# Dense mixture of experts: gates loaded from DRAM into every partition, instead of spread by TensorE

### What is the reference?

```python
scores = einsum('bne,ex->bnx', x, Wg) + bg           # x: normalised tokens
topk_vals, topk_idx = top_k(scores, 2)
gates = softmax(topk_vals)
h = gelu(einsum('bne,xeh->bnxh', x, W1) + b1)        # every expert, every token
expert_out = einsum('bnxh,xhe->bnxe', h, W2) + b2
combine = einsum('bnk,bnkx->bnx', gates, one_hot(topk_idx, 8))
t = t + einsum('bnx,bnxe->bne', combine, expert_out)
```

### Which lines change?

In the decay stage the gates of an image are transposed by TensorE, copied by ScalarE and written to DRAM as rows of an expert; to have them in time, the logits move from slot (3, 2) to (3, 0), the weights of the gates from (3, 3) to (3, 1). In the dense mixture each pair of experts has its gate rows loaded by DMA into all 128 partitions, and VectorE weighs with them from SBUF. The two PSUM banks of `e_ps_g` go to `e_ps_h`. VectorE makes the high parts of even units and ScalarE of odd ones; GpSimd makes three low parts in four and VectorE the fourth. The bias product of the second layer is now a 32-bit one over 128 rows, eight of which aren't zero. The code for the gated variant, which this program doesn't call here, is dropped.

```diff
-        ring_h, ring_a, lag = 4, 6, 4
-    RING, STAGING = 4, 2
+LAG = 5
+RING_H, RING, RING_HI = 6, 6, 6
+        g_pad = sb("e_g_pad", [P, 2, HALF])
+        g_wide = sb("e_g_wide", [P, PAIRS, PER_PAIR, HALF])
-        ps_h = ps(pre + "_ps_h", [P, ring_h, per_unit, HALF])
-        ps_g = ps(pre + "_ps_g", [P, 2, HALF])
+        ps_h = ps("e_ps_h", [P, RING_H, HALF])
...
+        def by_vector(u):
+            return u % 4 == 3
+        def low_part(eng, subtract, b, u):
+            wait_high(eng, b, u)
+            subtract(act_lo[:, u % RING_HI], act_buf[:, u % RING], act_hi[:, u % RING_HI], ALU.subtract
+                     ).then_inc(lo_fourth if by_vector(u) else lo_others, 1)
...
+            def load_gate_rows(image, k):
+                positive(sp, y_ready, number(image, k) - 1)
+                sp.dma_start(g_pad[0:E, k], gates_dram[ds(image * E, E), k * HALF:(k + 1) * HALF]
+                             ).then_inc(g_rows_in[k], 16)
+            def load_gates(image, k, p):
+                positive(sp, weighed, (number(image, k) - 1) * UNITS + (p + 1) * PER_PAIR)
+                cols = slice(k * HALF, (k + 1) * HALF)
+                for i in range(2):
+                    one = gates_dram[ds(image * E + 2 * p + i, 1), cols]
+                    sp.dma_start(g_wide[:, p, i], one.broadcast_to([P, HALF])).then_inc(g_in[p], 16)
+                    sp.dma_start(g_wide[i * rest:(i + 1) * rest, p, 2], one.broadcast_to([rest, HALF])
+                                 ).then_inc(g_in[p], 16)
...
             def weigh(image, k, u):
-                nc.vector.tensor_tensor(act_buf[:, u % RING], act_buf[:, u % RING],
-                                        ps_g[:, (u // units_of_gate) % 2], ALU.mult).then_inc(weighed, 1)
+                if u % PER_PAIR == 0:
+                    dve.wait_ge(g_in[p], 64 * (b + 1))
+                nc.vector.tensor_tensor(act_buf[:, u % RING], act_buf[:, u % RING], g_wide[:, p, u % PER_PAIR],
+                                        ALU.mult).then_inc(weighed, 1)
...
             # VectorE, for each unit
                     weigh(image, k, u)
-                        late(image, k, u, HIGH_DELAY, high)
+                    late(image, k, u, 1, high)     # even units
+                    late(image, k, u, 3, low)      # every fourth unit
-                    if u == GATES_AT - 1 and after(image, k):
-                        lay_gates(*after(image, k))
-                    if GATES_AT <= u < GATES_AT + 3 and after(image, k):
-                        split_gates(*after(image, k), u - GATES_AT)
...
             # TensorE, for each unit
                     unit(image, k, u)
-                    if not gated:
-                        spread_gates(image, k, u)
-                    late(image, k, u, lag, second)
-                    if u == GATES_AT and after(image, k):
-                        turn_gates(*after(image, k))
+                    late(image, k, u, LAG, second)
...
-                    mm(y, b2_rows[:], g_rows[:, k], start=False, stop=True, skip_group_check=True
+                    mm(y, b2_pad[:], g_pad[:, k], start=False, stop=True, skip_group_check=True
...
-FIN3 = {"x20": (1, 2), "x21": (1, 3), "logits": (3, 2)}
+FIN3 = {"x20": (1, 2), "x21": (1, 3), "logits": (3, 0), "gt": (3, 3)}
...
+                    sp.dma_start(gates_dram[ds((n - 1) * E, E)].rearrange("e (t p) -> (e t) p", p=P), g_rows[:]
+                                 ).then_inc(gates_sent, 16)
...
-                    if (a, c) == (3, 3) and finish:
+                    if (a, c) == (3, 1) and finish:
                         gate_weights(n)
...
+                if name == "gt":
+                    wait_apart(pe, gates_done, n, passed)
+                    nc.tensor.transpose(ps_x[0:E * TILES, 0:P], g_now[:].rearrange("p e t -> p (e t)"), ident[:]
+                                        ).then_inc(x_ready, 1)
```

More of the change, by code:

```diff
@@ L1672, with mixture_stage @@
 BT = HALF // P
-SET_UP = {True: 3 + E + 4, False: 3 + 2 * E + 4}
-G_ROWS = 3 * E
-def mixture_stage(nc, T, xT_dram, gates, ident, W1, b1, W2, b2, gated, out=None):
+PAIRS = E // 2
+PER_PAIR = 3
+UNITS = PAIRS * PER_PAIR
+LAG = 5
+RING_H, RING, RING_HI = 6, 6, 6
+STAGING = 2
+def mixture_stage(nc, T, xT_dram, gates_dram, ident, W1, b1, W2, b2, out):
     hidden = W2.shape[1]
     rest = hidden - P
[L1689 to L1695, removed]
-        ring_h, ring_a, lag = 4, 6, 4
[L1697 to L1703, removed]
-    RING, STAGING = 4, 2
+    NEXT_X_AT = UNITS - 3
@@ L1706, in mixture_stage @@
     with ExitStack() as ctx:
         sb, ps, sem = allocator(nc, ctx)
[L1708 to L1713, removed]
@@ L1742, in mixture_stage @@
[L1742 to L1752, removed]
@@ L1766, in mixture_stage @@
-        t_added = sem(pre + "_t_added")
-        t_copied = sem(pre + "_t_copied")
-        out_sent = [sem(f"{pre}_out_sent{k}") for k in range(2)]
+        w1_in = sb("e_w1_in", [P, STAGING, PER_PAIR, P])
+        w2_in = sb("e_w2_in", [P, STAGING, PER_PAIR, C])
+        w1_hi, w1_lo = [sb(f"e_w1_{part}", [P, UNITS, P], F32R) for part in ("hi", "lo")]
+        w2_hi, w2_lo = [sb(f"e_w2_{part}", [P, UNITS, C], F32R) for part in ("hi", "lo")]
+        bias_in = sb("e_bias_in", [UNITS, P])
+        bias = sb("e_bias", [P, UNITS])
@@ new lines, in mixture_stage @@
+        b2_pad = sb("e_b2_pad", [P, C])
+        g_pad = sb("e_g_pad", [P, 2, HALF])
+        g_wide = sb("e_g_wide", [P, PAIRS, PER_PAIR, HALF])
+        xb = sb("e_xb", [P, 2, HALF])
+        x_hi = sb("e_x_hi", [P, 2, HALF], F32R)
+        x_lo = sb("e_x_lo", [P, 2, HALF], F32R)
+        act_buf = sb("e_act", [P, RING, HALF])
+        act_hi = sb("e_act_hi", [P, RING_HI, HALF], F32R)
+        act_lo = sb("e_act_lo", [P, RING_HI, HALF], F32R)
+        total = sb("e_total", [P, 2, HALF])
+        t_copy = sb("e_t_copy", [P, 2, HALF])
@@ new lines, in mixture_stage @@
+        ps_h = ps("e_ps_h", [P, RING_H, HALF])
+        ps_y = ps("e_ps_y", [P, 2, HALF])
+        w_in = [sem(f"e_w_in{k}") for k in range(STAGING)]
+        w_hi_done = sem("e_w_hi_done")
+        w_lo_done = sem("e_w_lo_done")
+        bias_loaded = sem("e_bias_loaded")
+        bias_turned = sem("e_bias_turned")
+        bias_ready = sem("e_bias_ready")
+        pads_zero = sem("e_pads_zero")
+        b2_loaded = sem("e_b2_loaded")
+        g_in = [sem(f"e_g_in{p}") for p in range(PAIRS)]
+        g_rows_in = [sem(f"e_g_rows_in{k}") for k in range(2)]
@@ new lines, in mixture_stage @@
+        x_in = [sem(f"e_x_in{k}") for k in range(2)]
+        x_hi_done = sem("e_x_hi_done")
+        x_lo_done = sem("e_x_lo_done")
+        h_ready = sem("e_h_ready")
+        a_ready = sem("e_a_ready")
+        weighed = sem("e_weighed")
+        hi_even = sem("e_hi_even")
+        hi_odd = sem("e_hi_odd")
+        lo_fourth = sem("e_lo_fourth")
+        lo_others = sem("e_lo_others")
+        y_used = sem("e_y_used")
+        y_ready = sem("e_y_ready")
+        y_copied = sem("e_y_copied")
@@ L1770, in positive @@
+        t_copied = sem("e_t_copied")
+        out_sent = [sem(f"e_out_sent{k}") for k in range(2)]
         def positive(eng, s, value):
@@ L1806, in late, with wait_low, wait_high @@
             elif before(image, k):
-                step(*before(image, k), n_units + u - delay)
+                step(*before(image, k), UNITS + u - delay)
         def tail(delay, step):
-            for u in range(n_units - delay, n_units):
+            for u in range(UNITS - delay, UNITS):
                 step(IMAGES - 1, 1, u)
-        def bias_column(u, t):
-            at = 4 * (u // 2) + 2 * t + u % 2 if gated else u
-            return slice(at, at + 1)
+        def by_vector(u):
+            return u % 4 == 3
+        def wait_low(eng, b, u):
+            if u < 0:
+                b, u = b - 1, u + UNITS
+            if isinstance(b, int) and b < 0:
+                return
+            if by_vector(u):
+                eng.wait_ge(lo_fourth, b * (UNITS // 4) + u // 4 + 1)
+            else:
+                eng.wait_ge(lo_others, b * (UNITS - UNITS // 4) + u - u // 4 + 1)
+        def wait_high(eng, b, u):
+            eng.wait_ge(hi_odd if u % 2 else hi_even, b * (UNITS // 2) + u // 2 + 1)
         def high_part(eng, copy, image, k, u):
-            at = number(image, k) * n_units + u
-            positive(eng, y_used, at - ring_a + 1)
+            at = number(image, k) * UNITS + u
+            positive(eng, y_used, at - RING_HI + 1)
             eng.wait_ge(weighed, at + 1)
-            copy(act_hi[:, u % ring_a], act_buf[:, u % RING]).then_inc(hi_done, 1)
+            copy(act_hi[:, u % RING_HI], act_buf[:, u % RING]).then_inc(hi_odd if u % 2 else hi_even, 1)
+        def low_part(eng, subtract, b, u):
+            wait_high(eng, b, u)
+            subtract(act_lo[:, u % RING_HI], act_buf[:, u % RING], act_hi[:, u % RING_HI], ALU.subtract
+                     ).then_inc(lo_fourth if by_vector(u) else lo_others, 1)
```

(189 more changed lines are left out.)

159 lines of the change are left out of this document (36 added, 123 removed).

### What does the profiler show before the change?

How to read it: one execution, slowest core, us unless ns; L and a number is a source line. 1 busy time by engine, 2 the same in 40 slices (tenths; PEclk the granted TensorE clock), 3 DMA queues, 4 the chain that set the end, 5 groups by cost and what they waited for, 6 DMA issues and landing times. The chain is left out here.

```text
span 5238.1 us, 82309 instructions
## 1 busy us (share of the span) xinstructions
PE 4222.8 (81%) x25898; PEld 2127.4 (41%) x25898; DVE 3279.8 (63%) x7600; ACT 2110.1 (40%) x3100; POOL 1790.6 (34%) x1949
## 2 busy tenths in 40 slices
PE   1448988888888888888839982777878787999999
PEld 0122333323223333333217861444444454666665
DVE  6838877767777777777726655434444345666665
ACT  1014555544554554455537760222222223333333
POOL 0300022121212111122135552554444543666665
PEclk9968999889889998899969995888888887999999
DMA  2951111111011111111013320000000000000000
GB/s 89 384 179 24 24 32 33 32 33 32 19 23 33 29 27 33 32 32 32 10 51 103 105 91 12 21 25 22 22 20 21 24 17 29 21 20 20 20 20 20
DMA packets 133001, 237.98 MB, mean 45 GB/s; under 512 B 27632, under 2 KB 32952, under 8 KB 132600
## 3 DMA queue, kind: packets, MB, share of 16 engines
q1 hardware_dynamic: 115736, 200.51, 14.2%
q0 software_dynamic: 16384, 33.59, 2.3%
q10 hardware_dynamic: 576, 0.02, 0.0%
HBM read 89.74 MB, written 144.31 MB: 45 GB/s over the span
## 5 line engine op out<-in xcount | busy, mean ns | idle before, releaser
L920 DVE TENSOR_REDUCE b_halfmax<-b_ps_m 128x1 f32<-128x512 f32 x2048 | 1344.1, 685 | 517.1 <-PE b_ps_m L1185 321.8
L1153 ACT ACTIVATE b_probs<-b_ps_s 128x1024 f32<-128x1024 f32 x1024 | 995.4, 1019 | 857.2 <-PE b_ps_s L1197 632.0
L1185 PE MATMUL b_ps_m<-b_ks,b_qs 96*128 96x512 bf16 x2048 | 847.0, 414 | 339.3 <-DVE b_halfmax L920 293.7
L1212 PE MATMUL b_ps_o<-b_probs,b_vs 128*32 128x256 f32 x8192 | 694.7, 418 | 9.8 <-ACT b_probs L1153 9.0
L1197 PE MATMUL b_ps_s<-b_qs,b_ks 99*128 99x512 bf16 x2048 | 646.4, 399 | 7.2 <-ACT b_probs L1153 4.5
L1895 POOL TENSOR_TENSOR e_act_lo<-e_act,e_act_hi 128x512 fp32r<-128x512 f32 x384 | 519.0, 1352 | 350.7 <-DVE e_act_hi L1824 350.7
L1185 PEld LDWEIGHTS b_ps_m<-b_ks,b_qs 96*128 96x128 bf16 x2048 | 204.0, 100 | 1003.3 <-DVE b_halfmax L920 793.2
L2089 ACT ACTIVATE e_act<-e_ps_h,e_bias 128x512 f32<-128x512 f32 x384 | 263.7, 687 | 519.1 <-PE e_ps_h L2143 519.0
L1992 DVE TENSOR_TENSOR e_act<-e_act,e_ps_g 128x512 f32<-128x512 f32 x384 | 262.8, 685 | 292.0 <-ACT e_act L2089 289.2
L1212 PEld LDWEIGHTS b_ps_o<-b_probs,b_vs 128*32 128x32 f32 x8192 | 173.2, 112 | 318.5 <-issue 259.0
L1197 PEld LDWEIGHTS b_ps_s<-b_qs,b_ks 99*128 99x128 bf16 x2048 | 205.0, 101 | 213.7 <-issue 46.4
(11 more groups left out here) (430 smaller groups left out, 7381.3 us busy)
## 6 DMA issues: line engine op xcount, KB each, us to landing
slots_out<-nothing SPq DMA_DIRECT2D x17, 4096.0 KB, 29.9
b_qs<-b_q_parts SPq DMA_DIRECT2D x96, 256.0 KB, 9.1
c_xin<-slots_in SPq DMA_DIRECT2D x71, 256.0 KB, 2.6
slots_out<-c_y_out SPq DMA_DIRECT2D x71, 256.0 KB, 2.0
b_q_parts<-b_qparts SPq DMA_DIRECT2D x16, 768.0 KB, 3.6
a_x<-in_x_dram SPq DMA_DIRECT2D x8, 1024.0 KB, 10.0
normalised_t<-d_xT SPq DMA_DIRECT2D x16, 512.0 KB
e_xb<-normalised_t SPq DMA_DIRECT2D x32, 256.0 KB, 2.9
```

What stands on the lines that cost most here:

```text
L920: nc.vector.tensor_reduce(half_max[:, kv, u // 2, u % 2:u % 2 + 1], ps_m[:, u % 2, :], AX.X, ALU.max).then_inc(m_free, 1)
L1153: nc.scalar.activation(probs[:, s % 2, pair * 2 * HALF:(pair + 1) * 2 * HALF], ps_s[:, pair, :], ACT.Exp).then_inc(exp_done, 1)
L1185: nc.tensor.matmul(ps_m[:, u % 2, :], qs[0:STACK, buffer, h * PX + qt * P:h * PX + qt * P + P], ks[0:STACK, buffer, kv * PX + half * HALF: ...
L1212: last = nc.tensor.matmul(ps_o[32 * j:32 * j + 32, cols], vs[:, parity, tt, g // 2, :], probs[:, s % 2, j * HALF:(j + 1) * HALF][:, cols], ...
```

### How long did it take before?

| | |
|---|---|
| median of 3 runs | 5236.43 us |
| time of the profiled execution | 5239.85 us |
| its span in the profile | 5238.1 us |
| PE busy | 4222.8 us (81%) |
| DVE busy | 3279.8 us (63%) |
| ACT busy | 2110.1 us (40%) |
| POOL busy | 1790.6 us (34%) |
| chain that ended last: PE | 16% |
| mean DMA rate | 45 GB/s |

### Did it help?

The kernel now needs 0.75% more time.

The changed kernel takes 5279.84 us (median of 10 runs, 5273.61 to 5288.16), the kernel before 5239.34 us (median of 10): a ratio of 1.0075, with a 95% interval of 1.0064 to 1.0086. It is slower by 40 us. Its profiled execution has a span of 5275.8 us against 5238.1.

The account below looks back on a forecast made before the run. The dense mixture was to be bound by the path VectorE and GpSimd share, 21.5 us a block, 688 us instead of 838, saving 150 us; with 10 us added in the decay stage, 5095 us was predicted, range 5010 to 5160 us.

Parts of the forecast that it names:

- TensorE would be freed: Dense mixture: without the gate-spreading product, TensorE alone would save about 238 us and need some 600 us, 18.8 us a block.
- VectorE and GpSimd share a path: Dense mixture: VectorE operations with two SBUF operands and GpSimd's subtractions share a path, predicted to need 21.8 us a block.
- the half microsecond for which a VectorE operation holds it: Dense mixture: each of 16 two-SBUF-operand VectorE operations a block holds the shared path about 0.53 us, 8.5 us together.
- 21.8 us of work on the path: Dense mixture, per block: GpSimd subtractions 11.5 us, two-SBUF-operand VectorE operations 8.5 us, casts 1.8 us; taken as 21.5 us.
- a single pair of rows: Dense mixture before: VectorE's 0.68 us low part of x beside GpSimd's 1.68 us subtraction, 0.40 us lost in 0.53 us overlap.
- The 10 us added for the decay stage: Decay stage: gate work moving to the middle of the state chain was estimated to add 10 us.
- The way named for a slower end: Dense mixture: gate loads at no more than 105 GB/s take 30 us a block, +122 us, 5360 us; slower had chance 0.04.

### Why was the prediction wrong?

Forecast were 5095 us, a gain of about 140; measured were 5279.84, a loss of 40. Two things make the outcome. The dense mixture gained nothing, because the weighing's second operand went from PSUM to SBUF and made VectorE and GpSimd take turns: a block stayed at 26.25 us (26.24 before). And the decay stage grew by 46 us, because the gate work left a stretch in which VectorE waits anyway; that alone gives the sign. With the gate work back in its old slots and the rest of the change kept (the transpose, copy and write of the gates in another slot, one image late), the kernel took 5229.74 us against 5277.01 for the changed kernel on the same chip, 0.9988 of the kernel before.

- That TensorE would be freed was right. Without the product that spreads a gate, its units follow each other in 1.37 us instead of 2.01 where nothing holds them, and it lost its place as the limit: its busy share of the stage fell from 100% to about 80%.
- That VectorE and GpSimd share a path was right, and so was the half microsecond for which a VectorE operation holds it: the forecast put 0.53 us; a weighing that began beside a subtraction of GpSimd ended 0.57 us after that had ended, and a subtraction on VectorE 0.54 us after its rival. The first step that failed is what was made of it: 21.8 us of work on the path were added up and taken, "with some overlap", as 21.5 us a block. Such a sum is the time of a block only if the path is never idle and nothing else waits. Each engine waits for the other's whole operation: weighings went from 685 to 884 ns, GpSimd's subtractions from 1352 to 1504, and VectorE's subtractions took 1754 ns. An operation that waits keeps back those behind it in VectorE's program: a split of x, 0.68 us long, began at 4822.11 us, when a subtraction of 1.74 us before it was over. TensorE waited 86.2 us for the split of x and 77.2 us for low parts made by VectorE, 5.1 us a block. The block took 4.7 us more than the forecast.
- A part of these 4.7 us is a term that the forecast didn't have, TensorE's clock: its times for TensorE came from rows at a granted clock of 1.00, and over the stage it was 0.93, with stretches behind a wait in which products follow each other every 0.42 us and not every 0.23. The same code of the mixture took 26.1 us a block at 0.93 in one run and 25.6 us at 0.97 in another; no run took the clock and the waits apart.
- That the operand is the cause, and not the loads or the new rings, was shown from both sides. With the second operand read from PSUM, and all loads, rings and shares of the changed kernel kept, a block took 21.6 us instead of 26.25, TensorE waited 4.2 us in all for VectorE's low parts instead of 77.2, and the kernel took 5129.55 us, 0.9854 of the kernel before. With the second operand of the old kernel's weighing taken from SBUF and nothing else changed, a block grew from 26.24 to 27.3 us and the kernel to 1.0077.
- The rule for this is on a page: the Trainium skill, "SBUF — State Buffer", section "Who interferes with whom", says that a VectorE instruction with two SBUF inputs contends with a GpSimd instruction that reads SBUF, and that whoever issues first keeps the shared pair for the whole instruction while the other fully blocks. By it, the trace agrees: 0.57 and 0.54 us from the end of one to the end of the other. The prediction had a single pair of rows, in which VectorE's operation came first and GpSimd's lost 0.40 us in 0.53 us of overlap, and it still allowed for some overlap.
- The 10 us added for the decay stage was the second step that failed; it measured 46. The prediction saw that the gate work would go into the middle of the state chain, but not that it left a stretch with nothing else for VectorE to do. Before, from the start of an item's scores to their masking VectorE had 4.46 us, of which the gate work filled 3.1; now it sits idle for 4.86 us there, and the gate work puts off the next masking in slot (3, 0), which began 0.21 us after the start of the state's update, to 2.66 us. The 46 us are 3.0 us an image, about the length of the gate work. The move alone, in the old kernel, gave 5284.44 us, 1.0156 of the kernel before, with no transpose and no write.
- The way named for a slower end, loads of gates at no more than 105 GB/s, wasn't the one. In the stage the DMA moved about 140 GB/s, and VectorE waited 5.2 us for gates in all.

What stays open: what VectorE waits for in that stretch. The profile calls the releaser "remote". It records the score products of one item as over at 3911.43 us and their first reader as starting at 3915.52, so they may take longer than their modelled ends; no run took that wait away.

### What carries over to other kernels?

Before an operand goes from PSUM to SBUF to relieve TensorE, count the VectorE operations that will then read two operands from SBUF, and the casts (513 ns on the mean before, 1022 ns when every weighing beside them read SBUF twice), and put each in line with GpSimd's operations, as whole operations and in the order of both engines' programs. Then ask what TensorE waits for at the end of that line: here the sum of the work on it was 21.8 us, and the block took 26.25. Before small work is moved to an earlier slot, look at what it stands in now: here the gate work cost nothing that shows in a stretch where VectorE waits anyway, and in the chain of the state about its length, 3 us for every image.

### What did the runs show that was not expected?

The same code of the decay stage took 982.9 us for 15 images in one profile and 952.1 us in another, on another chip, at granted TensorE clocks of 0.83 and 0.86 on the mean. On the chip of the second, the stage with the gate work moved took 1041.0 us at 0.81, and that of the changed kernel with the weighing's operand in PSUM 1036.4 us at 0.82: the move cost 84 to 89 us there, but 45 and 46 us in the two other pairs of profiles, where the clock hardly changed (0.82 and 0.83, 0.83 and 0.83). The part over 46 came together with a clock that differed by 0.04 to 0.05; no run took the two apart.
